# A perceiver block on eight cores: fold ahead of the last scores, fp16 update gate, remainder by TensorE, paired turns, late requests for experts 0 to 3

## The chip, the cores and the metric

The kernel runs on the 8 cores of one Trainium2 chip, one batch element on each core, with no exchange between them. The metric is the device time in microseconds (us) of the slowest core. Cores 0 to 3 are one die, 4 to 7 the other. A core has a matmul engine (TensorE, PE in the profile; PEld is its weight load), VectorE (DVE), ScalarE (ACT), GpSimd (POOL) and SyncE (SP), whose queue asks for nearly all loads.

## The reference, cut to what matters

Per core x is 64 x 256 and the context 1601 x 256. Three stages each add to x:

```python
# 1: slot attention, three iterations on slots = layernorm(x)
sn = rmsnorm(slots, slot_norm_w)
scores = (sn @ Wq.T) @ (rmsnorm(ctx, input_norm_w) @ Wk.T).T * SCALE
attn = softmax(scores, axis=-2); attn = attn / (attn.sum(-1) + EPS)
slots = gru_cell(attn @ (rmsnorm(ctx) @ Wv.T), slots, wih, whh, bih, bhh)
#   r, z = sigmoid(...); n = tanh(xn + r * hn); h' = (1 - z) * n + z * h
# 2: attention, 16 heads, keys of 64, with contextual positions
P = minimum(reverse_cumsum(sigmoid(sim)), 63)
w = P - floor(P)
sim = sim + w * E[ceil(P)] + (1 - w) * E[floor(P)]        # E = q @ pos_emb
# 3: 8 experts, 2 per token, all computed and weighted
hidden = silu(x @ gate[e]) * (x @ up[e]);  out += share[e] * hidden @ down[e]
```

## The kernel before

Everything is written for single engines, each with its own list of instructions in order, joined by semaphores. The order in a list is the order of the code.

**Iterations.** Tokens of the context lie on partitions in 13 tiles, in three parts of 4, 4 and 5 tiles. In the first iteration PE turns the context in pairs of tiles (`turn_context`), VectorE makes the low fp16 halves (`low_context`, L1236), and PE computes the scores part by part (`scores(s, k)`, L630), each product as three fp16 products of high and low halves. Ahead of the last part PE waits for the last low half. Behind it comes `fold_values(e)` (L676): `wv` times `wihT` in fp32, so that the update's gates can be taken from the attention directly; it writes two pairs of banks, one of which held the row scale, the other the first part's scores. ScalarE (`high_ih`, L438, L439) and VectorE (L1274, L1276) make fp16 halves of the result. Then PE makes the update (L789), VectorE divides it (`take_update`, L1200), PE transposes it (L832) and computes the GRU gates: the state's share by `gate_of_state(s, gate)` (gate 0 reset, 1 update, 2 candidate), in fp32 with `whhT` in iteration 0 (L757) and in fp16 halves `whh16` later; the update's share by `gates_of_update` (L630). `whh16` is made by rows c: `high_hh(c)` on ScalarE (L433), `low_state_weights(c)` on VectorE (L1207). ScalarE also scales the projection weights of stage 2 (`scale_weights`, L458, 1024 columns) in its free places, and takes the row scale from PSUM (`take_rb`, L452). `new_state` ends an iteration; it signals `h_ready`.

**Positions.** VectorE makes `pos` (the negated cumulative sum) and integer shifts, and picks each token's table entry by five conditional copies by bits 32 to 2 (`shift_pick`, L1386), ScalarE copying the remaining part of the table in between (`move`, L573). `even` is the whole even shift as int16; `rest` (L1351) makes the remainder `fr = -even - pos`, in two halves of 4 head pairs. `drops` and `neighbours` (L1406, L1408) weigh the difference to the neighbouring entries by the positive or negative part of the remainder, and PE adds the picked entry and both neighbours to the scores with the identity (L895). Idle matmuls (L637) are put in where PE would wait.

**Experts.** For each expert PE computes `up` (L970), ScalarE and VectorE make the hidden values `hid` of 64 tokens x 512, PE transposes them (`turn_hidden`, L978, two transpositions), ScalarE copies them (`take_hidden`, L608), and `down` (L987) adds to the output. Three ups run ahead. up and down work on halves of 64 columns of the array, the transpositions on the whole. Weights of experts 0 to 3 have room of their own (`gu_early`, `dn_early`), those of 4 to 7 take the place of others (L312 to L325). An expert is 1.5 MB, and up waits for both its loads.

Of the kernel before, what the change touches and what calls it, by code (L numbers as in the profile page):

```python
# [26 lines left out]
P = 128  # L27
# [12 lines left out]
def perceiver_program(nc, d, shapes):  # L40
# [15 lines left out]
    with ExitStack() as ctx:  # L56
# [118 lines left out]
        def over(words, dt=F32):  # L175
# [37 lines left out]
        hidT = over(2 * C * P).rearrange("p (k c n) -> p k c n", k=2, c=C)  # L213
# [22 lines left out]
            up_full th_done sg_done hid_done hT_full hT_done down_done y_done mask_made step""".split()  # L236
# [12 lines left out]
         up_full, th_done, sg_done, hid_done, hT_full, hT_done, down_done, y_done, mask_made, step) = (S[n] for n in names)  # L249
# [24 lines left out]
        Y = bank[:, 4, 0:P]  # L274

        UPS = 3
        UP = [bank[:, k, :] for k in range(UPS)]
        HT = [bank[:, 3 + k, 0:C * P] for k in range(2)]
# [16 lines left out]
        def _(sp):  # L295
# [114 lines left out]
        def _(act):  # L410
# [72 lines left out]
            for s in range(ITERS):  # L483
# [18 lines left out]
                else:  # L502
                    high_query(s)
                    take_rb(s)
# [27 lines left out]
                if s == 0:  # L532
                    high_hh(1)
# [4 lines left out]
                if s == 0:  # L538
                    scale_weights(0)
# [66 lines left out]
            def take_hidden(e):  # L606
                act.wait_ge(hT_full, e + 1)
                act.activation(hidT[:, e % 2].rearrange("p c n -> p (c n)"), HT[e % 2], ACT.Copy).then_inc(hT_done, 1)  # L608

            for e in range(E):  # L610
# [7 lines left out]
                if e > 1:  # L618
                    take_hidden(e - 2)
            take_hidden(E - 2)  # L620
            take_hidden(E - 1)


        @block.tensor
        def _(pe):
# [42 lines left out]
            def fold_values(e):  # L668
# [4 lines left out]
                pe.wait_ge(sc_read, 1)  # L673
                for out, g0, g1 in ((FOLD[e][0], 0, 512), (FOLD[e][1], 512, G)):
                    for o in range(C):
                        last = pe.matmul(out, wv[:, o, e * P:(e + 1) * P], wihT[:, o, g0:g1],  # L676
                                         start=(o == 0), stop=(o == C - 1))
                last.then_inc(ih_full, 1)
# [59 lines left out]
            def gate_of_state(s, gate):  # L738

                out, to, b0, wide = GATES[gate]  # L740
                if s == 0:
# [3 lines left out]
                    pe.wait_ge(h_ws_done, 1)  # L745
                else:
                    pe.wait_ge(hh_lo, C)
# [4 lines left out]
                for g in range(C):  # L752
                    col = (b0 + g) * P
                    if s == 0:
# [38 lines left out]
            for s in range(ITERS):  # L793
# [14 lines left out]
                if s == 0:  # L808
# [82 lines left out]
            pe.wait_ge(picked, 7)  # L891
            idle(3, 6)
# [82 lines left out]
            def turn_hidden(e):  # L975
                pe.wait_ge(hid_done, e + 1)
                for j in range(C):
                    last = pe.transpose(HT[e % 2][:, j * P:(j + 1) * P], hid[:, e % 2, j * P:(j + 1) * P], ident)  # L978
                last.then_inc(hT_full, 1)

            def down(e):

                pe.wait_ge(hT_done, e + 1)
                for f in range(F // P):
                    h, j = divmod(f, C)
                    for c in range(C):
                        last = pe.matmul(OUT[c * N:(c + 1) * N], hidT[:, e % 2, j, h * N:(h + 1) * N], dn_of(e)[:, f, c],  # L987
# [13 lines left out]
            for e in range(E):  # L1001
                if e + UPS < E:
                    up(e + UPS)
                if e + 1 < E:
                    turn_hidden(e + 1)
                down(e)


        @block.vector
        def _(dve):  # L1010
# [194 lines left out]
            def low_state_weights(c):  # L1205
                dve.wait_ge(hh_hi, c + 1)
                dve.scalar_tensor_tensor(whh16[:, 1, c], whhT[:, c], WS, whh16[:, 0, c], ALU.mult,  # L1207
                                         ALU.subtract).then_inc(hh_lo, 1)

            def new_state(s):  # L1210
# [5 lines left out]
                if s == 0:  # L1216
                    low_state_weights(1)
# [26 lines left out]
            for s in range(ITERS):  # L1244
# [10 lines left out]
                low_query(s)  # L1255
                if s == 0:
# [22 lines left out]
                if s == 0:  # L1279
                    low_state_weights(0)  # L1280
                new_state(s)


# [64 lines left out]
            def rest(g):  # L1348

                dve.wait_ge(mask_made, 3)  # L1350
                return dve.scalar_tensor_tensor(fr[:, hv[g]], even[:, hv[g], 0:N], -1.0, pos[:, hv[g]], ALU.mult,  # L1351
                                                ALU.subtract)

# [36 lines left out]
            half(0, rest)  # L1390
            half(1, rest)
# [7 lines left out]
            def drops(g):  # L1399
                dve.wait_ge(picked, end + g + 1)  # L1400
                return dve.tensor_tensor(drop[:, hv[g], 1:], tab[:, 0, hv[g], 0:N], tab[:, 0, hv[g], 1:], ALU.subtract)

            def neighbours(g):

                dve.wait_ge(half_step[g], half_steps[g])
                dve.scalar_tensor_tensor(toward[:, 0, hv[g]], fr[:, hv[g]], 0.0, drop[:, hv[g], 0:N], ALU.max,  # L1406
                                         ALU.mult).then_inc(up_done, 1)
                dve.scalar_tensor_tensor(toward[:, 1, hv[g]], fr[:, hv[g]], 0.0, drop[:, hv[g], 1:], ALU.min,  # L1408
# [139 lines left out]
```

## Time and profile before

| what | us |
|---|---|
| median of 3 runs (127.75 to 130.56) | 128.01 |
| the profiled execution, time | 127.58 |
| its span, core 3, the slowest | 125.8 |
| spans of the 8 cores | 122.9 to 125.8 |
| PE busy in the span | 112.4 |
| VectorE busy | 73.1 |
| ScalarE busy | 56.1 |
| last state ready, core 3 | 66.1 |
| first product of the experts, core 3 | 98.5 |

The times of the trace are counted from the start of the span. An L number is a line of the kernel before. PEclk in a row of stretches is the granted TensorE clock as a share of 2.4 GHz: 0.5 is the lower level of 1.2 GHz. A row of the timeline begins with the start and the duration; the bracket at its end is how long the engine had idled and what released it. A fp32 matmul appears as two records. DMA landing is counted from the issue.

### The profile page before, as it was taken

To read this page: it belongs to the slowest core of one execution; us is meant where nothing else is said; L and a number is where in the kernel's file an instruction comes from. 1 tells how busy PE (TensorE), PEld (TensorE's weight loads), DVE (VectorE), ACT (ScalarE), POOL (GpSimd) and SP (SyncE) were. 2 spreads that over 40 slices of the span, in tenths; PEclk is the share of its full clock that TensorE was granted. 3 is DMA by queue.
4 is the path that set the end of the run, shared out by engine and by line. 5 is a ranking of instruction groups with operands and counts; after the bars stand their busy time and mean duration, and the time that the engine had idled before them with its cause. 6 is when DMAs were issued, how large, how long until landed. Compare 5 with 4: busy or idle time off the path is not lost.

```text
span 125.8 us, 3237 instructions; the slowest of 8 cores (122.9 to 125.8 us)
## 1 busy us (share of the span) xinstructions
PE 112.4 (89%) x1299; PEld 71.8 (57%) x1299; DVE 73.1 (58%) x256; ACT 56.1 (45%) x177; POOL 20.7 (16%) x31
## 2 busy tenths in 40 slices
PE   6999964999989699896989999949799999999992
PEld 2547844559958685595654693417283424555571
DVE  5176697684583964669465239998715584222200
ACT  4004899865444993279930234360620124222220
POOL 4013156400003029220671000000001000000000
PEclk9999997799999999999999999999999999999999
DMA  3789999999999998100005999999000000000000
GB/s 82 130 263 257 330 388 315 323 283 302 335 345 320 322 330 313 60 5 0 5 0 169 285 272 272 340 292 363 20 0 0 5 0 0 0 0 0 8 0 21
DMA packets 4927, 21.24 MB, mean 169 GB/s; under 512 B 942, under 2 KB 1457, under 8 KB 3505
## 3 DMA queue, kind: packets, MB, share of 16 engines
q1 hardware_dynamic: 4767, 20.78, 52.6%
q10 hardware_dynamic: 146, 0.26, 0.7%
q8 instruction: 10, 0.16, 0.5%
q14 instruction: 4, 0.03, 0.1%
HBM read 20.97 MB, written 0.07 MB: 167 GB/s over the span
## 4 chain that ended last, share of the span: by engine, by line
PE 52%; issue 25%; DVE 17%; ACT 2%; POOL 1%; POOLq 0%; DVEq 0%
PE bank L970 11%; PE bank L637 7%; PE bank L987 6%; PE bank L630 6%; PE bank L789 6%; PE bank L676 5%; PE bank L978 2%; PE bank L757 2%; DVE e L1114 2%; DVE mx L1120 2%; PE bank L658 2%; DVE arena L1236 1%; DVE e L1161 1%; PE bank L719 1%; PE bank L666 1%
## 5 line engine op out<-in xcount | busy, mean ns | idle before, releaser
L637 PE MATMUL bank<-idle 128*128 128x512 f16 x104 | 28.5, 411 | 3.4 <-DVE arena L1386 1.7
L637 PEld LDWEIGHTS bank<-idle 128*128 128x128 f16 x104 | 10.1, 107 | 15.6 <-issue 4.5
L472 ACT ACTIVATE e<-e,shift,rinv 128x64 f32<-128x64 f32 x31 | 13.3, 429 | 1.0 <-DVE shift L1127 1.0
L789 PE MATMUL bank<-arena,e 128*64 128x129 f32 x156 | 9.7, 276 | 2.2 <-DVE e L1161 2.2
L630 PE MATMUL bank<-q,arena 128*128 128x64 f16 x234 | 8.8, 199 | 2.7 <-DVE arena L1236 2.6
L789 PEld LDWEIGHTS bank<-arena,e 128*64 128x64 f32 x156 | 8.5, 136 | 3.3 <-DVE e L1161 3.0
L357 POOL TENSOR_TENSOR aqk<-aqk 128x1024 f16<-128x1024 f32 x4 | 8.4, 2127 | 11.7 <-ACT aqk L464 5.9
L630 PEld LDWEIGHTS bank<-q,arena 128*128 128x128 f16 x234 | 8.0, 102 | 3.5 <-DVE arena L1236 3.1
L614 ACT ACTIVATE arena<-bank 128x256 f32<-128x256 f32 x8 | 3.1, 384 | 15.4 <-PE bank L970 15.4
L1461 DVE SCALAR_TENSOR_TENSOR arena<-arena,bank 128x256 f32<-128x256 f32 x8 | 3.4, 419 | 10.7 <-ACT arena L614 10.7
L350 POOL TENSOR_TENSOR ln_r<-ln_var,minus_half 128x1 f32<-128x1 f32 x3 | 1.7, 554 | 35.2 <-DVE ln_var L1029 35.2
L970 PE MATMUL bank<-gu_early,arena 128*64 128x512 f32 x32 | 7.3, 597 | 0.0
L676 PE MATMUL bank<-arena 128*128 128x512 f32 (+1 forms) x16 | 6.2, 544 | 0.0
L630 PE MATMUL bank<-h,arena 128*128 128x64 f16 x108 | 4.9, 193 | 1.2 <-DVE h L1226 0.9
L472 ACT ACTIVATION_READ_ACCUMULATOR e<-e,shift,rinv 128x1 f32 x31 | 5.8, 187 | 0.0
L630 PEld LDWEIGHTS bank<-h,arena 128*128 128x128 f16 x108 | 4.1, 98 | 2.6 <-DVE h L1226 1.9
L1114 DVE TENSOR_TENSOR e<-bank,rb 128x256 f32<-128x256 f32 (+1 forms) x7 | 3.1, 446 | 3.5 <-ACT rb L452 2.4
L1236 DVE TENSOR_TENSOR arena<-bank,arena 128x512 f16<-128x512 f32 (+1 forms) x7 | 4.4, 647 | 1.2 <-ACT arena L418 1.2
L390 POOL TENSOR_TENSOR hr<-hms,minus_half 64x1 f32<-64x1 f32 x3 | 1.6, 546 | 19.3 <-DVE hms L1091 19.3
L676 PEld LDWEIGHTS bank<-arena 128*128 128x128 f32 x16 | 3.3, 216 | 2.5 <-issue 2.4
L1161 DVE TENSOR_TENSOR e<-e,rw 128x256 f32<-128x256 f32 (+2 forms) x12 | 4.5, 375 | 0.4
L573 ACT ACTIVATE arena<-arena 128x132 f32<-128x132 f32 (+3 forms) x8 | 2.6, 372 | 4.6 <-DVE arena L1386 4.6
(201 smaller groups left out, 218.7 us busy)
## 6 DMA issues: line engine op xcount, KB each, us to landing
gu_early<-in_gu SPq DMA_DIRECT2D x4, 1024.0 KB, 23.1
aqk<-in_aqk SPq DMA_DIRECT2D x1, 2048.0 KB, 19.0
dn_early<-in_dn SPq DMA_DIRECT2D x4, 512.0 KB, 24.3
aqk<-in_gu SPq DMA_DIRECT2D x2, 1024.0 KB, 10.7
arena<-in_gu SPq DMA_DIRECT2D x2, 1024.0 KB, 13.8
arena<-in_ctx_main SPq DMA_DIRECT2D x3, 516.0 KB, 9.6
av<-in_av SPq DMA_DIRECT2D x1, 1024.0 KB, 21.0
wo<-in_wo SPq DMA_DIRECT2D x1, 1024.0 KB, 22.3
```

What stands on the lines that cost most here:

```text
L357: pool.tensor_tensor(aqk16[:, w, 1, c], aqk32[:, w, c], aqk16[:, w, 0, c], ALU.subtract).then_inc(aw_lo, 1)
L472: ins = act.activation(e32[:, t], e32[:, t], ACT.Exp, scale=rinv[:, t:t + 1], bias=shift[:, t:t + 1], accum_out=sm[:, t:t + 1])
L630: ins = pe.matmul(out, stat(a, c), mov(b, c), start=(first and i == 0), stop=(last and i == len(todo) - 1))
L637: pe.matmul(bank[:, b, :], idle16[:, 0:P], idle16[:], start=True, stop=True)
L676: last = pe.matmul(out, wv[:, o, e * P:(e + 1) * P], wihT[:, o, g0:g1], start=(o == 0), stop=(o == C - 1))
L789: last = pe.matmul(U[c * N:(c + 1) * N], e32[:, t], X[:, t, c], start=(t == 0), stop=(t == MT - 1))
L970: last = pe.matmul(UP[e % UPS][h * N:(h + 1) * N], x3T[:, c * N:(c + 1) * N], gu_of(e)[:, c, h].rearrange("p g n -> p (g n)"), start=(c == 0),
L987: last = pe.matmul(OUT[c * N:(c + 1) * N], hidT[:, e % 2, j, h * N:(h + 1) * N], dn_of(e)[:, f, c], start=(e == 0 and f == 0), stop=(e == ...
L1114: dve.tensor_tensor(e32[:, t0:t1], SC[k], rb[:].unsqueeze(1).broadcast_to([P, t1 - t0, N]), ALU.mult).then_inc(sc_read, 1)
L1161: dve.tensor_tensor(e32[:, t0:t1], e32[:, t0:t1], bc(rw[:, t0:t1]), ALU.mult).then_inc(a_done, 1)
L1236: dve.tensor_tensor(XT16[:, 1, :, t0 * P:t1 * P], XTP[g], XT16[:, 0, :, t0 * P:t1 * P], ALU.subtract).then_inc(XT_lo, 1)
L1461: dve.scalar_tensor_tensor(sg[:, e % 2], th[:, e % 2], 1.0, UP[e % UPS][:, 0:FH], ALU.add, ALU.mult).then_inc(sg_done, 1)
```

## The change

1. The first third of the fold, `fold_values(0, 0)`, is issued between the last `turn_context` and the last `scores`; it no longer waits for `sc_read`.
2. `whh16` is made by gate in place of by row, in the order update, reset, candidate, and the update gate of iteration 0 uses it in fp16. The copies, and a `scale_weights`, change their places in ScalarE's and VectorE's lists.
3. The remainder is computed by PE from `pos` and a float copy of `even` that ScalarE makes; its sign is turned. ScalarE's copy of the values moves ahead of the first moves.
4. Hidden values are transposed in pairs of experts, (0,1), (2,3), (4,5), then 6 and 7 singly; `hidT` holds four experts, and a turn follows a down.
5. All loads of experts 0 to 3 wait for `h_ready` of the last state, and with them those behind.

```diff
@@ sync
             for e in range(E):
-                if e == LATE:
+                if e == 0:
+                    sp.wait_ge(h_ready, ITERS + 1)
+                elif e == LATE:
                     sp.wait_ge(aw_lo, 2 * C)
-                elif e == LATE + 1:
-                    sp.wait_ge(h_ready, ITERS + 1)
                 elif e == LATE + 3:
                     sp.wait_ge(k_proj, 2)
@@ scalar
-            def high_hh(c):
+            def high_hh(gate):
+                g0 = gate * D
                 act.wait_ge(in_whh, 16)
-                act.activation(whh16[:, 0, c], whhT[:, c], ACT.Copy, scale=WS).then_inc(hh_hi, 1)
+                act.activation(whh16[:, 0, :, g0:g0 + D], whhT[:, :, g0:g0 + D], ACT.Copy, scale=WS).then_inc(hh_hi, 1)
...
                     high_query(s)
+                    if s == 1:
+                        scale_weights(0)
                     take_rb(s)
...
                         high_ih(c)
-                    high_hh(0)
+                    high_hh(1)
...
                 act.activation(u16[:, 0], T, ACT.Copy).then_inc(u_hi, 1)
                 if s == 0:
-                    high_hh(1)
+                    high_hh(0)
...
                 if s == 0:
-                    scale_weights(0)
+                    high_hh(2)
...
+            act.wait_ge(v_proj, 1)
+            act.activation(v32, VP, ACT.Copy).then_inc(v_taken, 1)
             for g in range(2):
                 move(g, 0)
-            act.wait_ge(v_proj, 1)
-            act.activation(v32, VP, ACT.Copy).then_inc(v_taken, 1)
+            act.wait_ge(mask_made, 3)
+            act.activation(fr, even[:, :, 0:N], ACT.Copy).then_inc(even_cast, 1)
...
-                if e > 1:
-                    take_hidden(e - 2)
-            take_hidden(E - 2)
-            take_hidden(E - 1)
+                if e in (2, 4, 6):
+                    take_hidden(e // 2 - 1)
+            take_hidden(3)
+            take_hidden(4)
@@ tensor
+                    if gate == 1:
+                        pe.wait_ge(hh_lo, 1)
...
-                    if s == 0:
+                    if s == 0 and gate != 1:
...
                     turn_context(6)
+                    fold_values(0, 0)
                     scores(s, 2)
-                    fold_values(0)
-                    fold_values(1)
+                    pe.wait_ge(sc_read, 1)
+                    fold_values(0, 1).then_inc(ih_full, 1)
+                    fold_values(1, 0)
+                    fold_values(1, 1).then_inc(ih_full, 1)
...
             idle(3, 22)
-            pe.wait_ge(picked, 7)
-            idle(3, 6)
+            pe.wait_ge(even_cast, 1)
+            pe.matmul(REST, ident, pos, start=True, stop=False)
+            pe.matmul(REST, ident, fr, start=False, stop=True).then_inc(rest_made, 1)
+            idle(3, 2)
+            pe.wait_ge(picked, 8)
+            idle(3, 3)
...
-            def turn_hidden(e):
-                pe.wait_ge(hid_done, e + 1)
-                for j in range(C):
-                    last = pe.transpose(HT[e % 2][:, j * P:(j + 1) * P], hid[:, e % 2, j * P:(j + 1) * P], ident)
+            def turn_hidden(k):
+                pe.wait_ge(hid_done, turns[k][-1] + 1)
+                for i, e in enumerate(turns[k]):
+                    for j in range(C):
+                        last = pe.transpose(HT[k % 2][:, (i * C + j) * P:(i * C + j + 1) * P],
+                                            hid[:, e % 2, j * P:(j + 1) * P], ident)
...
                     up(e + UPS)
-                if e + 1 < E:
-                    turn_hidden(e + 1)
                 down(e)
+                if e in (1, 3):
+                    turn_hidden((e + 1) // 2)
+                elif e in (4, 5):
+                    turn_hidden(e - 1)
@@ vector
-            def low_state_weights(c):
+            def low_state_weights(gate):
+                dve.wait_ge(hh_hi, (2, 1, 3)[gate])
...
-                if s == 0:
-                    low_state_weights(1)
...
                 low_query(s)
+                if s == 1:
+                    low_state_weights(2)
...
                 take_update(s)
                 if s == 0:
+                    low_state_weights(1)
+                new_state(s)
+                if s == 0:
                     low_state_weights(0)
-                new_state(s)
...
             for g in range(2):
                 shift_pick(0, g)
-            half(0, rest)
-            half(1, rest)
...
-                dve.scalar_tensor_tensor(toward[:, 0, hv[g]], fr[:, hv[g]], 0.0, drop[:, hv[g], 0:N], ALU.max,
+                dve.wait_ge(rest_made, 1)
+                dve.scalar_tensor_tensor(toward[:, 0, hv[g]], REST[:, hv[g]], 0.0, drop[:, hv[g], 0:N], ALU.min,
...
                 if e > 1:
-                    dve.wait_ge(hT_full, e - 1)
+                    dve.wait_ge(hT_full, turn_of[e - 2] + 1)
```

## Rows read from the trace of the kernel before

**Rows 1.** Spans and mean granted TensorE clock, one core of each die
```profile
core 3: 125.8 us, clock 0.986
...
core 4: 122.9 us, clock 1.000
```

**Rows 2.** Core 3 by stretch: us, busy PE PEld DVE ACT POOL, clock, DMA share, GB/s
```profile
18.50:20.50 2.00, 0.00 (x0) 0.00 (x0) 1.95 (x6) 1.96 (x9) 1.94 (x3) 0.96 0.99 329
...
20.50:23.80 3.30, 3.26 (x32) 2.41 (x33) 1.84 (x6) 3.02 (x16) 1.69 (x3) 0.51 0.99 330
```

**Rows 3.** Core 4 by stretch, columns as in Rows 2
```profile
17.00:19.00 2.00, 0.06 (x1) 0.00 (x0) 1.97 (x6) 1.91 (x9) 1.92 (x4) 1.00 1.13 383
```

**Rows 4.** Chain that ended last, core 3: start us, us, what
```profile
20.54 1.78 PE bank L630 x30
...
22.32 6.02 PE bank L676 x16
...
32.47 0.12 PE bank L832
...
34.46 0.89 PE bank L757 x8
...
35.35 0.36 PE bank L630 x12
```

**Rows 5.** Timeline, core 3, first iteration: start us, us, what, idle before
```profile
22.23 1.20 POOL L367 TENSOR_TENSOR rinv<-ms_eps,minus_half 128x5 f32<-128x5 f32 x1
...
28.38 0.69 ACT L438 ACTIVATE arena<-bank,iw_ws 128x512 f16<-128x512 f32 x1 [1.13 <-PE bank L676]
...
31.40 0.17 DVE L1200 RECIPROCAL rden<-bank 128x1 f32<-128x1 f32 x1 [0.79 <-PE bank L789]
...
33.14 0.95 DVE L1207 SCALAR_TENSOR_TENSOR arena<-arena 128x768 f16<-128x768 f32 x1
...
39.73 0.22 ACT L452 ACTIVATE rb<-bank 128x64 f32<-128x64 f32 x1 [1.34 <-PE bank L719]
```

**Rows 6.** Timeline, core 3, the table of positions, DVE, ACT and PE
```profile
80.55 0.76 DVE L1351 SCALAR_TENSOR_TENSOR arena<-arena 128x256 f32<-128x256 int16 x2
...
80.92 0.58 ACT L578 ACTIVATE arena<-bank 128x512 f32<-128x512 f32 x1
...
82.50 0.74 DVE L1386 COPY_PREDICATED arena<-arena 128x228 f32<-128x228 int16 x2
...
83.95 1.47 PE L637 MATMUL bank<-idle 128*128 128x512 f16 x6 [1.73 <-DVE arena L1386]
...
85.26 2.98 PE L895 MATMUL bank<-arena,const 128*128 128x256 f32 x12
```

**Rows 7.** Chain that ended last, core 3, the experts
```profile
98.53 5.20 PE bank L970 x24
...
112.18 0.37 PE bank L978 x2
...
112.55 1.03 PE bank L987 x16
```

**Rows 8.** Issues on SyncE's queue, core 3: start us, us of issue
```profile
6.20 0.77 SPq L305 DMA_DIRECT2D arena<-in_wihT  x1
...
65.58 0.43 SPq L325 DMA_DIRECT2D aqk<-in_dn  x1
...
73.89 0.67 SPq L325 DMA_DIRECT2D aqk<-in_dn  x1
```

**Rows 9.** DMA view: KB each, us from those issues to landing
```profile
arena<-in_wihT SPq DMA_DIRECT2D x1, 768.0 KB, 11.6
...
aqk<-in_dn SPq DMA_DIRECT2D x1, 512.0 KB, 8.3
...
aqk<-in_dn SPq DMA_DIRECT2D x1, 512.0 KB, 15.5
```

**Rows 10.** Core 3 under expert loads, columns as in Rows 2
```profile
72.00:75.00 3.00, 3.00 (x106) 2.95 (x103) 0.92 (x5) 0.77 (x3) 0.00 (x0) 1.00 1.02 265
```

More of the change, by code:

```diff
@@ L212, in perceiver_program @@
         hid = over(2 * FH).rearrange("p (k n) -> p k n", k=2)
-        hidT = over(2 * C * P).rearrange("p (k c n) -> p k c n", k=2, c=C)
+        hidT = toward.rearrange("p k t n -> p (k t n)").rearrange("p (k c n) -> p k c n", k=4, c=C)
         in_x, in_wqk, in_cols, in_iw, in_wv, in_wih, in_whh = (
@@ L235, in perceiver_program @@
             o_full y_full x3T_done logits_full e2_in e2_out
-            up_full th_done sg_done hid_done hT_full hT_done down_done y_done mask_made step""".split()
+            even_cast rest_made up_full th_done sg_done hid_done hT_full hT_done down_done y_done mask_made step""".split()
         S = {n: sem(n) for n in names}
@@ L248, in perceiver_program @@
          aT_done, o_full, y_full, x3T_done, logits_full, e2_in, e2_out,
-         up_full, th_done, sg_done, hid_done, hT_full, hT_done, down_done, y_done, mask_made, step) = (S[n] for n in names)
+         even_cast, rest_made, up_full, th_done, sg_done, hid_done, hT_full, hT_done, down_done, y_done, mask_made, step) = (S[n] for n in names)
         heads_done = [sem(f"heads_done{g}") for g in range(2)]
@@ L274, in perceiver_program @@
         Y = bank[:, 4, 0:P]
+        REST = bank[:, 1, :].rearrange("p (t n) -> p t n", n=N)
         UPS = 3
         UP = [bank[:, k, :] for k in range(UPS)]
-        HT = [bank[:, 3 + k, 0:C * P] for k in range(2)]
+        HT = [bank[:, 3 + k, 0:2 * C * P] for k in range(2)]
+        turns = ((0, 1), (2, 3), (4, 5), (6,), (7,))
+        turn_of = [k for k, pair in enumerate(turns) for _ in pair]
         OUT = bank[:, 5, 0:P]
@@ L605, in _, with take_hidden @@
             act.activation(x3T, T, ACT.Copy).then_inc(x3T_done, 1)
-            def take_hidden(e):
-                act.wait_ge(hT_full, e + 1)
-                act.activation(hidT[:, e % 2].rearrange("p c n -> p (c n)"), HT[e % 2], ACT.Copy).then_inc(hT_done, 1)
+            def take_hidden(k):
+                act.wait_ge(hT_full, k + 1)
+                e0, many = turns[k][0] % 4, len(turns[k])
+                act.activation(hidT[:, e0:e0 + many].rearrange("p k c n -> p (k c n)"), HT[k % 2][:, 0:many * C * P],
+                               ACT.Copy).then_inc(hT_done, 1)
             for e in range(E):
@@ L666, in spread_input_scale, with fold_values @@
                 pe.matmul(IW, ones[0:1], iw_one[:], start=True, stop=True).then_inc(iw_spread, 1)
-            def fold_values(e):
+            def fold_values(e, part):
                 pe.wait_ge(in_wv, 16)
@@ L672, in fold_values @@
                 pe.wait_ge(rb_ready, 1)
[L673 to L678, printed above, removed]
+                g0, g1 = ((0, 512), (512, G))[part]
+                for o in range(C):
+                    last = pe.matmul(FOLD[e][part], wv[:, o, e * P:(e + 1) * P], wihT[:, o, g0:g1],
+                                     start=(o == 0), stop=(o == C - 1))
+                return last
             def query(s, passes, ready):
@@ L745, in gate_of_state @@
                     pe.wait_ge(h_ws_done, 1)
+                    if gate == 1:
+                        pe.wait_ge(hh_lo, 1)
                 else:
-                    pe.wait_ge(hh_lo, C)
+                    pe.wait_ge(hh_lo, 3)
                 for part in range(2):
@@ L986, in down @@
                     for c in range(C):
-                        last = pe.matmul(OUT[c * N:(c + 1) * N], hidT[:, e % 2, j, h * N:(h + 1) * N], dn_of(e)[:, f, c],
+                        last = pe.matmul(OUT[c * N:(c + 1) * N], hidT[:, e % 4, j, h * N:(h + 1) * N], dn_of(e)[:, f, c],
                                          start=(e == 0 and f == 0), stop=(e == E - 1 and f == F // P - 1))
```

16 lines of the change are left out of this document (6 added, 10 removed).

## Prediction

> **What bounds the kernel now.** I read the spans and clocks of all cores first, then the chain that ended last, then the timelines of single engines around each place the diff touches, and last the loads. The slowest core is core 3, 2.9 us behind core 4 [rows 1]. The chain on both is the same; core 3 loses 1.4 us before 13 us, where the change does nothing, and about 1.5 us in one place that it does touch. There the granted clock is 0.51 from 20.5 to 23.8 us, after a stretch of 2.0 us in which PE has no matmul at all [rows 2]; core 4 has the same hole and keeps 1.00 [rows 3]. The chain after it is PE nearly throughout: the last scores (1.78 us), the fold of the value weights (6.02), the update, the transposition at 32.47, and the update gate in fp32 (0.89) [rows 4]. Later the chain is VectorE and PE by turns in each iteration, VectorE in the table of positions, and PE without a pause over the experts [rows 7]. The experts' loads are waited for by nobody, so what counts for them is how much room they have.
>
> The sum is made for core 3, in the profiled execution: 127.58 us, its span of 125.8 and 1.78 around it. The median of the runs shown is 128.01, 0.43 more; the forecast is put on the median.
>
> **Fold ahead of the last scores.** The fold has 3072 moving columns, 1024 of them in the part moved. Its 6.02 us [rows 4] hold some 1.5 us at half clock, so at full clock it is 5.3, and the moved third 1.7 to 1.8. The hole runs from 18.50 to 20.54: 2.04 us [rows 2, 4]. The part needs the input weights, issued at 6.20 and landed 11.6 later, at 17.8 [rows 8, 9], so it starts at 18.5 and is through by 20.3, before the scores can start. It no longer waits for the first scores to be read; it writes a bank whose row scale has been read by then. On cores that reach the hole a microsecond earlier the weights may land up to 0.6 late and push the last scores by 0.3; GpSimd's power for those rows, which ends at 23.43 on core 3 [rows 5], is then still behind them, so I cost it at nothing.
>
> What comes next is not PE. Half of the hole's gain would be lost if only the order changed, as VectorE has to make the low halves of the folded weights before it may take the update: it sat idle only 0.79 us ahead of the reciprocal at 31.40, so it was free at 30.6. But ScalarE's second copy had waited 1.13 for the fold [rows 5], so that work moves up by 1.13, to 29.5. If the clock stays whole, the scores take about 1.0 in place of 1.78 and the softmax behind them moves up by 0 to 0.7; I take 0.4, because GpSimd's power (23.43) is late next. That puts the reciprocal at 29.1, and reciprocal, scaling and hand-over take 0.55, so the transposition is at 29.7 in place of 32.47: 2.8 us. PE's own path (scores to 21.6, 3.5 of fold, 3.0 of update, 1.1 of the reset gate's state part) ends at 29.2 and is hidden. If the clock falls as before, PE's path binds: of the fold only 1.7 has left, and the gain is 1.7 to 1.9. On core 4, at whole clock before and after, it is 1.2 to 1.3.
>
> Does the clock stay whole? The row shows a fall at the end of 2.0 us without a matmul, on one die and not on the other [rows 2, 3]; after the change at most 0.3 us of that hole is left. I take it that it does.
>
> The Trainium skill, "TensorE: Matmul & The Clock Gate", Part 1, says that half rate is the default state and activity releases it; by that the filled hole keeps the clock, and the sum is the one with 2.8, while a fall brought on by something else would leave 1.9.
>
> **fp16 update gate.** On the chain, 8 records of fp32 (0.89) become 12 of fp16, whose price stands in the same chain (0.36) [rows 4]: 0.53 us. Its weights need ScalarE's high half (ahead of the update, while ScalarE idles) and VectorE's low half, two thirds of the 0.95 row [rows 5], some 0.65, ahead of the state's products: it follows the low half of the update at once and ends while PE still works on the reset and candidate gates. The low half of 0.95 between candidate and keep goes, and was hidden behind the update gate. Moved on: the reset gate's low half behind the new state, 0.65 in an idle stretch of 0.7 before the mean square is read (cost 0 to 0.05); the third one after the low query of the next iteration, and ScalarE's scaling of 1.05 us there, ahead of the row scale, for which ScalarE had waited 1.34 [rows 5]. All are hidden; if the covers were gone they would cost 0.1 to 0.3. Range of the term: 0.3 to 0.55.
>
> **Remainder by TensorE.** VectorE's two steps (0.76) [rows 6] leave. ScalarE gets a cast of 512 columns; the nearest row is its value copy of the same size, 0.58, which moves to an earlier idle stretch. The cast delays the move that feeds the pick of 82.50 [rows 6] by 0.15 at most if it takes 0.58, so VectorE gains 0.6 (0.3 if the cast takes 0.9). PE's two products of 512 columns in fp32 are 4 records, 1.7 us by the fold's rate; they start at 82.2 when the idle matmuls end, where PE had stood still for 1.73 [rows 6], and end at 83.9; VectorE wants them at 85.2. Then 2 and 3 idle matmuls end at 85.0, and only then do the table entries enter the scores, at 85.26 before [rows 6]. So PE is late next: its entries end at 85.9, and the first neighbours' product, which had waited for VectorE until 86.3, starts there. Gain 0.44 (0.2 to 0.6). Reading the remainder from PSUM is hidden in the 0.16 by which VectorE leads.
>
> **Paired turns.** PE's stretch of the experts is ups of 1.73, downs of 1.03 and turns of 0.37 [rows 7]. Two transpositions are 0.21 of streaming (128 columns are a quarter of a 512-column record pair), so a turn pays 0.16 to begin and the down behind it 0.17 to begin. Eight turns become five: 3 x 0.33 = 1.0 us. The first pair needs the second expert's hidden values, which VectorE ends at 5.0 us after 98.53; the three ups end at 5.2 [rows 7], so 0.2 of room. Walking the order: the last up starts behind 7 ups (12.0), 4 downs without a beginning (3.4) and 3 turns of pairs (0.16 + 0.43 + 0.17 each), 17.7 us after the first up in place of 18.15, every hidden value is ready at least 1 us ahead of its turn, and ScalarE's larger copies (0.58) end before their downs. If the first pair stood, 0.1 to 0.3 would be lost: 0.7 to 1.0.
>
> The Trainium skill, "TensorEngine Tiling (Array Packing)", Key Properties, says that a change of tiling mode drains the engine. By that a longer turn costs the drain once more, 0.33 for each of five; were the cost one of each transposition, the gain would be nil.
>
> **Experts 0 to 3 asked for late.** The queue on SyncE now holds all experts behind the last state, 66.1 us. In the trace the first of the late ones landed at 73.9 and the fourth at 89.4 [rows 8, 9], so 8.7 us after the first request (0.4 ahead of the row's) and then 5.17 each (304 GB/s). Eight then land by 8.7 + 7 x 5.17 = 44.9 us after the state. The last up starts 32.0 + 17.7 = 49.6 us after it: 4.7 to spare; expert 0 lands 23 us ahead of its use, expert 4 11 us. The early stretch loses 6.3 MB of loads; nothing in the chain waited for loads queued behind them, and the chain's second iteration, with loads on, is as long as the third without them, so I cost that at 0. The cover is gone below 5.84 us an expert, or 269 GB/s; the lowest stretch of 3 us has 265 [rows 10].
>
> **Sum.** 2.8 + 0.53 + 0.44 + 1.0 = 4.8 us: 122.8 against 127.58, on the median 123.2.
>
> **The rivals.** (1) The clock falls anyway, or falls elsewhere: 1.9 + 0.53 + 0.44 + 1.0 = 3.9, 124.1. For it: one die keeps its clock through the same hole, so the hole alone doesn't decide. (2) The start is luckier too: core 3's 1.4 us before 13 us are in no step of the change, and core 4 hasn't got them; then 121.7 to 122. (3) The hidden moves cost: queues of ScalarE and VectorE are late by some tenths each and half of the gain is left, 125.6. (4) Loads end the experts a little late: at the 265 GB/s of [rows 10] an expert takes 5.9 and the last is 0.7 late, at 250 it is 2.5 late, 123.9 to 125.7. (5) Slower than before: the same mechanism with a rate that falls under eight loads in a row beside PE's reading. The last up would have to start 4.8 us late, which is 6.5 us an expert, 240 GB/s; at 225 GB/s it is 130. Against it: loads ran at 330 GB/s beside the last scores [rows 2]. (6) The paired turns give nothing: 124.2.
>
> **How the numbers follow.** Forecast 0.55; rival 1 0.15; 2 0.08; 3 0.06; 4 0.07; 5 0.03; 6 0.06. The likeliest case gives 123.2. The range reaches from rival 2 to the better half of 3 and 4: 121.7 to 125.2. About 2%, 2.6 us, is what a measurement of this kernel tells from no change: faster by that is below 125.4. That is the forecast, 1, 2, 6 and half of 3 and 4: 0.90; within 2%: 0.07; slower: 0.03.
>
> **What would show it.** Right: four fold records before the last scores and a granted clock of 1.00 there on every core; the reciprocal bound by VectorE; z's state part at 0.36; PE's first neighbour product without a wait; 17.7 us from the first up to the last; no up waiting for a load, the last one landing 45 us after the state. Wrong: an up released by a load; a fall of the clock; a wait of the first pair on VectorE; the move of the first table waiting behind the cast.

## The result, and the profile of the changed kernel

The changed kernel took 0.9705 of the time before, with a 95% interval of 0.968 to 0.9729. On the median of 128.01 that is 124.2 us, 3.8 us less. Forecast were 123.2 and 4.8 less. In a second comparison the same kernel gave 124.21, ratio 0.9709 (0.9668 to 0.9751), and the profile shown here is of one of its executions (124.16 us). In 5 of the 8 executions of the changed kernel in the first comparison, in none of the 4 in the second and in a few of the kernel before, cores of one die had a lower granted clock (0.81 over the experts on two cores of the first profile) and the time was 2 to 8% longer, and such executions are in no ratio.

Two of its cores, by span and granted clock:

```profile
core 2: 121.9 us, clock 1.000
...
core 6: 122.4 us, clock 0.986
```

The stretch of the first fall, core 2, columns as in [rows 2]:

```profile
18.50:20.50 2.00, 1.96 (x6) 0.65 (x5) 1.97 (x6) 1.82 (x9) 1.92 (x4) 1.00 1.04 347
20.50:23.80 3.30, 3.02 (x37) 2.30 (x38) 2.16 (x8) 3.25 (x16) 1.93 (x3) 1.00 0.88 310
```

The hole of [rows 2] is filled, and the clock is 1.00 on all eight cores there. The chain of waits of core 2, as in [rows 4, 7]:

```profile
35.77 1.13 POOL hr L393
36.95 0.45 PE bank L729 x2
...
95.59 5.20 PE bank L990 x24
100.79 0.59 PE bank L999 x4
101.37 1.87 PE bank L990 x8
103.24 0.87 PE bank L1009 x16
...
113.21 1.87 PE bank L990 x8
...
115.95 0.37 PE bank L999 x2
116.32 1.02 PE bank L1009 x16
```

And its timeline, to be laid beside [rows 5, 6]:

```profile
18.58 1.88 PE L686 MATMUL bank<-arena 128*128 128x512 f32 x4
...
29.27 0.16 DVE L1224 RECIPROCAL rden<-bank 128x1 f32<-128x1 f32 x1
...
29.87 0.33 PE L847 MATMUL bank<-const,upd 128*128 128x128 f32 x1 [0.39 <-DVE upd L1225]
...
35.77 1.12 POOL L393 TENSOR_TENSOR hr<-hms,minus_half 64x1 f32<-64x1 f32 x1 [12.11 <-DVE hms L1115]
35.82 0.67 DVE L1232 SCALAR_TENSOR_TENSOR arena<-arena 128x512 f16<-128x512 f32 x1
36.95 0.43 PE L729 MATMUL bank<-const,hr 64*128 64x64 f32 x2 [0.53 <-POOL hr L393]
37.42 0.22 ACT L456 ACTIVATE rb<-bank 128x64 f32<-128x64 f32 x1 [0.98 <-PE bank L729]
...
78.60 0.61 ACT L587 ACTIVATE arena<-arena 128x512 f32<-128x512 int16 x1
79.75 1.02 PE L908 MATMUL bank<-arena,const 128*128 128x512 f32 x2
...
82.54 2.77 PE L915 MATMUL bank<-arena,const 128*128 128x256 f32 x12
```

L393 is GpSimd's power for the state's row scale, L1232 the low halves of a gate's state weights, L729 the product that spreads the row scale over the partitions. In the second iteration the power takes 1.12 us; in the kernel before it took 0.54 to 0.55 in all three. The same place in the kernel before, core 3:

```profile
38.66 0.54 POOL L390 TENSOR_TENSOR hr<-hms,minus_half 64x1 f32<-64x1 f32 x1 [15.24 <-DVE hms L1091]
...
39.26 0.43 PE L719 MATMUL bank<-const,hr 64*128 64x64 f32 x2
```

PE, which before had its query's product (L630) to work on until the power was there, now stands still for 0.53. On core 6 the clock goes down right behind that pause; stretches of one microsecond, same columns:

```profile
36.00:37.00 1.00, 0.47 (x7) 0.30 (x3) 0.17 (x1) 0.12 (x1) 0.58 (x1) 1.00 0.07 16
37.00:38.00 1.00, 1.00 (x24) 1.00 (x24) 0.61 (x2) 0.90 (x2) 0.60 (x1) 0.63 0.00 0
38.00:39.00 1.00, 1.00 (x24) 1.00 (x21) 0.93 (x4) 0.80 (x4) 0.01 (x1) 0.50 0.00 0
39.00:40.00 1.00, 1.00 (x22) 1.00 (x19) 0.28 (x2) 1.00 (x6) 0.00 (x0) 0.50 0.00 0
40.00:41.00 1.00, 1.00 (x25) 1.00 (x24) 1.00 (x3) 0.45 (x3) 0.00 (x0) 0.66 0.00 0
```

The starts of five GpSimd instructions cut the span into stages that can be compared between cores and kernels: the three powers of the states' row scales, then the last state's and the attention's row statistics. Worked out from the timeline's GpSimd rows:

| us | first power starts | first to second power | second to third | third to last state's | to the attention's | to the end |
|---|---|---|---|---|---|---|
| before, core 3 | 12.74 | 25.92 | 14.42 | 15.39 | 27.96 | 29.37 |
| before, core 4 | 11.30 | 24.42 | 14.50 | 15.40 | 27.94 | 29.34 |
| changed, core 2 | 12.98 | 22.79 | 15.00 | 15.40 | 27.32 | 28.41 |
| changed, core 6 | 12.66 | 22.79 | 15.80 | 15.39 | 27.36 | 28.40 |
| forecast less | 0 | 3.33 | 0 | 0 | 0.44 | 1.0 |
| core 3 to core 6 less | 0.08 | 3.13 | -1.38 | 0 | 0.60 | 0.97 |

The last row adds up to 3.4, the difference of the two spans (125.8 and 122.4). In sum the forecast gains came, 4.7 of 4.8; 1.38 was lost in a stage for which the forecast had nothing. Counted by these two profiled executions the forecast is 1.4 too good, counted by the medians 1.0: the profiled execution before was 0.43 under its median, which the forecast added back, and the changed one is at its median.

### The profile page after: what moved, and what is told of

It reads as the page before. It is cut to its first block, busy times and chain, and to the rows that moved or that the text cites. A ratio compares the mean times of both kernels' runs of the same rounds, so it can differ in the third digit from the quotient of the medians.

```text
span 125.0 us, 3250 instructions; the slowest of 8 cores (120.0 to 125.0 us)
## 1 busy us (share of the span) xinstructions
PE 114.2 (91%) x1306; PEld 73.5 (59%) x1306; DVE 72.3 (58%) x255; ACT 56.3 (45%) x176; POOL 21.5 (17%) x31
## 4 chain that ended last, share of the span: by engine, by line
PE 45%; issue 24%; DVE 18%; ACT 7%; POOL 3%; POOLq 0%; DVEq 0%; ACTq 0%
PE bank L990 13%; PE bank L641 8%; PE bank L1009 7%; PE bank L648 5%; PE bank L801 4%; ACT e L476 3%; PE bank L999 2%; ACT aqk L426 2%; PE bank L669 1%; DVE e L1185 1%; POOL hr L393 1%; DVE arena L1299 1%; DVE e L1138 1%; DVE arena L1259 1%; PE bank L729 1%
## 5 line engine op out<-in xcount | busy, mean ns | idle before, releaser
L648 PE MATMUL bank<-idle 128*128 128x512 f16 x103 | 27.2, 398 | 1.6 <-DVE idle L1072 1.2
L1481 DVE SCALAR_TENSOR_TENSOR arena<-arena,bank 128x256 f32<-128x256 f32 x8 | 3.4, 419 | 11.6 <-ACT arena L625 11.6
L641 PEld LDWEIGHTS bank<-q,arena 128*128 128x128 f16 x234 | 8.6, 106 | 1.8 <-DVE arena L1259 1.2
L990 PE MATMUL bank<-gu_early,arena 128*64 128x512 f32 x32 | 7.9, 638 | 0.0
L641 PE MATMUL bank<-h,arena 128*128 128x64 f16 x120 | 5.5, 195 | 1.2 <-DVE h L1249 0.9
L641 PEld LDWEIGHTS bank<-h,arena 128*128 128x128 f16 x120 | 4.7, 100 | 2.7 <-DVE h L1249 1.9
L1009 PEld LDWEIGHTS bank<-dn_early,arena 128*64 128x64 f32 x64 | 4.5, 157 | 2.9 <-issue 2.9
L686 PE MATMUL bank<-arena 128*128 128x512 f32 (+1 forms) x16 | 5.6, 495 | 0.5 <-issue 0.5
L1498 DVE SCALAR_TENSOR_TENSOR arena<-arena,bank 128x256 f32<-128x256 f32 x8 | 3.8, 481 | 2.1 <-PE bank L999 1.9
L618 ACT ACTIVATE arena<-bank 128x512 f32<-128x512 f32 (+1 forms) x5 | 2.6, 512 | 5.3 <-PE bank L999 5.3
L1009 PE MATMUL bank<-dn_early,arena 128*64 128x128 f32 x64 | 4.9, 305 | 0.0
```

The source lines that it names most:

```text
L641: ins = pe.matmul(out, stat(a, c), mov(b, c), start=(first and i == 0), stop=(last and i == len(todo) - 1))
L648: pe.matmul(bank[:, b, :], idle16[:, 0:P], idle16[:], start=True, stop=True)
L686: last = pe.matmul(FOLD[e][part], wv[:, o, e * P:(e + 1) * P], wihT[:, o, g0:g1], start=(o == 0), stop=(o == C - 1))
L990: last = pe.matmul(UP[e % UPS][h * N:(h + 1) * N], x3T[:, c * N:(c + 1) * N], gu_of(e)[:, c, h].rearrange("p g n -> p (g n)"), start=(c == 0),
L1009: last = pe.matmul(OUT[c * N:(c + 1) * N], hidT[:, e % 4, j, h * N:(h + 1) * N], dn_of(e)[:, f, c], start=(e == 0 and f == 0), stop=(e == ...
L1481: dve.scalar_tensor_tensor(sg[:, e % 2], th[:, e % 2], 1.0, UP[e % UPS][:, 0:FH], ALU.add, ALU.mult).then_inc(sg_done, 1)
```

## The experiments

In each, the median of the kernel's executions is given with its ratio to the kernel before on the same chip. A core counts as fallen when its mean granted clock is 0.99 or less.

**The changed kernel once more.**

> The changed kernel once more, beside the kernel before on the same chip, so that the next ones can be compared with it. Both theories: 0.97 of the kernel before, some 3.8 us less; GpSimd's power of the second iteration takes 1.12 us against 0.55 in the first and the third.

124.21, ratio 0.9709 (0.9668 to 0.9751). In 14 of 32 core spans of its timed executions the clock fell; those have a median of 121.45, the others 120.4. The spans of the others reach 121.9 as well, because on some cores the first power starts 1.2 to 1.7 us later than on the rest. This is the base for what follows.

**The power first.**

```diff
                 low_query(s)
                 if s == 1:
+                    dve.wait_ge(hr_ready, 2)
                     low_state_weights(2)
```

> The changed kernel, where VectorE makes the candidate gate's low half only once GpSimd has made the power of the second iteration. Theory A (the two read SBUF at the same time, and the power is stretched by it): the power is back at 0.55 us, row scale, scores and everything behind it come 0.55 us earlier, 0.5 to 0.6 us less than the changed kernel. Theory B (GpSimd's first operation after some 12 us of rest is slow, whatever runs beside it; in the kernel before it had rested 15 us and took 0.54): the power stays at 1.12 us and the time too. Theory C (the power is shorter, but VectorE's copy now ends late and holds the first read of the scores): power 0.55, gain under 0.3 us.

123.19, ratio 0.9645 (0.961 to 0.9679), 1.0 less than the changed kernel. Timeline of core 7:

```profile
35.47 0.54 POOL L393 TENSOR_TENSOR hr<-hms,minus_half 64x1 f32<-64x1 f32 x1 [12.10 <-DVE hms L1115]
...
36.07 0.43 PE L729 MATMUL bank<-const,hr 64*128 64x64 f32 x2
```

The power is back at 0.54, PE's row scale has no idle time in front of it, and second to third power is 14.42 again on all eight cores. Only 1 of 32 cores fell, so the wait gave back 0.58 everywhere and most falls as well. ScalarE's scaling, which the change had moved to the same place, still runs beside the power (35.09 to 36.14), so it is not what had slowed it. By the time alone this version is 0.8% ahead of the changed kernel, with intervals that overlap a little; the stage, 0.58 shorter on every core, is what shows the gain.

**The power slowed in the kernel before.** A VectorE operation of 512 columns that computes nothing needed, at the same place: with two inputs in SBUF in the second iteration, with one in the third.

```diff
                 low_query(s)
+                if s == 1:
+                    link(dve.scalar_tensor_tensor(spare[:], whhT[:, 0, 0:512], WS, whh16[:, 0, 0, 0:512], ...))
+                elif s == 2:
+                    link(dve.tensor_scalar(spare[:], whhT[:, 0, 0:512], WS, None, ALU.mult))
```

> The kernel before with one more VectorE operation of 512 columns behind the low query, beside GpSimd's power: in the second iteration one with two inputs in SBUF (the kind of the low half), in the third one with a single input in SBUF. Theory A (sharing of SBUF by the two engines): the power takes some 1.1 us in the second iteration; in the third it is either stretched too, by less, or not, which tells whether two inputs are needed. Theory B (rest ahead of it, or place): the power stays at 0.55 in both. The order of the rests is the same as before.

One execution, 128.74 against 127.94. Timeline of core 3:

```profile
37.55 1.12 POOL L391 TENSOR_TENSOR hr<-hms,minus_half 64x1 f32<-64x1 f32 x1 [15.37 <-DVE hms L1092]
37.59 0.67 DVE L1258 SCALAR_TENSOR_TENSOR spare<-arena 128x512 f16<-128x512 f32 x1
...
52.61 0.86 POOL L391 TENSOR_TENSOR hr<-hms,minus_half 64x1 f32<-64x1 f32 x1 [2.48 <-DVE hms L1092]
52.65 0.41 DVE L1261 TENSOR_SCALAR spare<-arena 128x512 f16<-128x512 f32 x1
```

The power is longer by 0.58 beside an operation of 0.67, by 0.32 beside one of 0.41: most of VectorE's operation each time. That GpSimd is slow for want of a rest, or after a long one, falls: it had idled 15.4 and 2.5 us. For how long it is blocked, this agrees with the Trainium skill, "SBUF — State Buffer", section "SBUF: two separate sides": VectorE and GpSimd share a pair of ports, an operation with two SBUF inputs takes it for its whole length, and the other engine is blocked until it ends. The page gives the pair to whichever of the two starts first. In these rows the power starts 0.04 to 0.05 ahead of VectorE's operation and is still the one that is stretched, so the start in the profile doesn't tell who gets it. For one input the page has the same only in a two-port mode; the 0.41, against 0.67 for as many columns, speaks for such a mode but doesn't prove it. The runs show that the power is stretched when such an operation runs beside it; that the ports are the reason is the page's account, which no run here separates from another conflict in SBUF.

**The pause filled, the power as slow as ever.**

```diff
                 if s and k == 0:
+                    if s == 1:
+                        idle(1, 2)
                     spread_scale(s)
```

> The changed kernel with two idle matmuls (some 0.43 us) on PE ahead of the row scale of the second iteration, where PE stands still for 0.53 us because GpSimd's power takes 1.13; the power stays as slow, and the row scale comes no earlier. In the changed kernel the granted clock falls to half for some 3.3 us just behind that pause, on 14 of 32 cores, whose spans are 1 us longer (median 121.45 against 120.4), and 1 of 32 where the power takes 0.55. Theory A, that this pause makes the clock fall there: at most 3 of 32 cores fall, whole cores stay at 120.4, and the time is that of the run with the quick power plus 0.58 or a little less, 123.5 to 123.8, ratio 0.966 to 0.9685. Theory B, that the fall has to do with something else that the slow power moves, or with chance: 10 or more of 32 cores fall and the time is the changed kernel's, 124.2, ratio 0.971.

123.17, ratio 0.9625 (0.9544 to 0.9706). Timeline of core 0:

```profile
35.77 1.12 POOL L393 TENSOR_TENSOR hr<-hms,minus_half 64x1 f32<-64x1 f32 x1 [12.12 <-DVE hms L1117]
...
36.26 0.60 PE L648 MATMUL bank<-idle 128*128 128x512 f16 x2
36.95 0.43 PE L729 MATMUL bank<-const,hr 64*128 64x64 f32 x2
37.31 1.75 PE L641 MATMUL bank<-q,arena 128*128 128x64 f16 x54
```

The power still takes 1.12 and second to third power is 15.00 on every core, but of 32 cores none fell, against 14. This is not a matter of the chip: three versions below that keep the pause ran on the same chip as this one, and 15, 11 and 14 of their 32 cores fell. In the profiles of the five versions with the hole filled and the pause kept, 19 cores are fallen, and 18 of them have their loss in this stage: it is 15.75 to 16.07 there, against 15.0 on the cores whose clock is whole, one of them excepted (15.33). The nineteenth fell between 8 and 12 us. Whole cores stand where they stood (120.5 against 120.4). So the two losses are separate: 0.58 from the stretched power on every core, and 0.75 to 1.07 from the clock on a core that falls (0.80 on core 6), which needs PE's pause. The time came out under the 123.5 expected: to judge by the spans, no core had a late start in two of the four executions (122.54 and 122.60), and some had in the other two (123.74 and 123.88). With four executions the interval is 1.6% wide, and whether this version equals the one before isn't told by it; on whole cores it is 0.7 longer (120.5 against 119.8).

**Idle matmuls in the hole of the kernel before.**

```diff
                     turn_context(6)
+                    idle(7, 8)
                     scores(s, 2)
```

> The kernel before, with 8 idle matmuls (1.7 us) ahead of the last scores, in the place that the fold's first part takes in the changed one. Nothing of the work is moved. My theory (the hole lets the granted clock fall to half, filling it keeps it): granted clock of 1.00 from 17 to 24 us on all cores, last scores 1.05 us and fold 5.24 on all; a core that lost clock there gains 1.5 us, one that did not gains nothing; time of the slowest core 0.9 to 1.5 us less than before. Rival (the clock falls for another reason): clock and time as before on the same share of cores.

126.29, ratio 0.987 (0.9848 to 0.9891). All 32 cores keep the clock, where 50 of 64 fell in the kernel before on the same chip. Core 1 by stretch:

```profile
18.50:20.50 2.00, 1.80 (x9) 0.60 (x7) 1.97 (x6) 1.89 (x8) 1.92 (x4) 1.00 1.03 350
20.50:23.80 3.30, 3.17 (x37) 2.17 (x38) 2.17 (x9) 3.08 (x16) 1.78 (x3) 1.00 1.03 330
```

First to second power is 24.42 on all eight cores, as on core 4 of before: PE doing nothing of use in the hole is worth 1.5 us on a core that would have fallen. It costs the others nothing.

**The fold behind the last scores again**, in the changed kernel.

```diff
-                    fold_values(0, 0)
                     scores(s, 2)
                     pe.wait_ge(sc_read, 1)
+                    fold_values(0, 0)
```

> The changed kernel with the whole fold behind the last scores, all else kept. My theory: the hole and the half clock are back on some cores; the transposition of the update comes 1.2 us later on a core with a whole clock and 2.6 to 2.8 later on one that loses it, so the time is 1.2 to 2.8 us above the changed kernel. Rival (PE's order never counted, only the clock does): no loss on cores with a whole clock.

126.39, ratio 0.9876 (0.9859 to 0.9893), 2.2 longer than the changed kernel. Stretches of core 2 and of core 4:

```profile
18.00:20.00 2.00, 0.60 (x14) 0.60 (x15) 1.67 (x5) 2.00 (x11) 1.60 (x3) 0.89 0.93 326
20.00:23.40 3.40, 3.40 (x25) 2.13 (x23) 2.21 (x10) 2.90 (x15) 1.44 (x2) 0.56 1.02 345
...
18.00:20.00 2.00, 0.75 (x26) 0.75 (x27) 1.67 (x5) 2.00 (x11) 1.46 (x3) 1.00 1.08 382
20.00:23.40 3.40, 3.40 (x21) 2.10 (x18) 2.46 (x12) 3.18 (x17) 1.44 (x2) 1.00 0.95 306
```

25 of 32 fell. First to second power is 25.4 to 25.6 on fallen cores and 23.87 on the two that kept the clock, against 22.79: the order alone is worth 1.1, order and clock together 2.6 to 2.8.

**The update gate in fp32 again.**

```diff
-                    if gate == 1:
-                        pe.wait_ge(hh_lo, 1)
...
-                    if s == 0 and gate != 1:
+                    if s == 0:
```

> The changed kernel with the update gate's state part of the first iteration in fp32 again, on otherwise the same order; the fp16 halves are still made at the same places. Theory A, that these products stand on the chain behind the transposition with nothing else as late: 8 records at 0.89 us for 12 at 0.36, so 0.53 us longer than the changed kernel, 124.75, ratio 0.975. Theory B, that another wait of the same place hides part of it: 0.2 to 0.4 longer, 124.4 to 124.6, ratio 0.972 to 0.974.

124.57, ratio 0.9728 (0.9647 to 0.9808). The time alone separates little, as 14 of 32 cores fell behind the slow power here too. First to second power separates well: 23.32 to 23.34 on six of the eight cores in place of 22.79 (23.49 and 23.62 on the others), 0.54. Theory A holds.

**The remainder on VectorE again.**

The cast on ScalarE goes too, and PE has its six idle matmuls behind the seventh pick again.

```diff
-            pe.matmul(REST, ident, pos, start=True, stop=False)
-            pe.matmul(REST, ident, fr, start=False, stop=True).then_inc(rest_made, 1)
...
+            half(0, rest)
+            half(1, rest)
```

> The changed kernel, with only the remainder taken back: VectorE makes it in two steps of 0.38 us, ScalarE's cast goes, PE has six idle matmuls behind the seventh pick as before. The sum of the prediction gave this part 0.44 us (0.2 to 0.6); the stretch between the two row statistics became 0.62 shorter in the trace. Theory A, that the whole 0.62 belongs to this part: 0.6 us longer than the changed kernel, 124.8 where that one measured 124.2, ratio to the kernel before 0.976. Theory B, that some of it came from elsewhere and this part is worth what PE allows: 0.2 to 0.45 longer, 124.4 to 124.65, ratio 0.972 to 0.9745.

124.53, ratio 0.9712 (0.9653 to 0.9771). The stage between the last two row statistics is 27.95 on every core in place of 27.35, so the part is worth 0.60, theory A. The time of the slowest core, which depends on starts and falls, is 0.3 longer and its ratio the changed kernel's: it could not have told this.

**Single turns in the changed kernel.**

```diff
-        turns = ((0, 1), (2, 3), (4, 5), (6,), (7,))
+        turns = tuple((e,) for e in range(E))
```

(with the turn ahead of the down again)

> The changed kernel with eight single turns in the old order. My theory (a turn pays 0.33 us to begin and end whatever its length): PE's stretch from the first up to the last down is 24.9 us in place of 24.07, the time 0.8 to 1.0 above the changed kernel. Rival (the cost goes with each transposition): no difference.

125.12, ratio 0.9765 (0.9735 to 0.9794), 0.9 longer than the changed kernel. Chain of core 5:

```profile
103.55 0.37 PE bank L999 x2
103.92 1.02 PE bank L1009 x16
104.94 1.72 PE bank L990 x8
```

From the first up to the end of the span it is 27.2 to 27.3 on all cores, in place of 26.3 to 26.4. A pair's turn takes 0.59 and the down that follows an up takes 0.87, where a single turn takes 0.37 and the down behind it 1.02. So what is saved is the beginning, paid once for each change between turns and other products and not for each transposition.

**The order of the requests**, first in the changed kernel with the old order, then in the kernel before with the new one.

```diff
-                if e == 0:
+                if e == LATE:
+                    sp.wait_ge(aw_lo, 2 * C)
+                elif e == LATE + 1:
                     sp.wait_ge(h_ready, ITERS + 1)
-                elif e == LATE:
-                    sp.wait_ge(aw_lo, 2 * C)
```

> The changed kernel with the requests for experts 0 to 3 back in their old place; only the loads of 4 to 7 wait. My theory (late requests cost nothing, since the last load lands well ahead of its use): span and time as the changed kernel within 0.2 us on cores whose granted clock is whole in both. Rival (eight loads in a row hold something up, instruction fetch or PE's reading of SBUF): the stretch from the first product of the experts to the last is shorter than 24.07 us, by 0.3 us or more. The end of PE's work at the same clock decides.

> The kernel before with the late requests alone. My theory: same as before, ratio 0.998 to 1.002 where the clock is whole; the last load lands 45 us after the last state, 5 us before the last up. Rival: the early stretch gains something from the missing 6.3 MB of loads (first iteration shorter by 0.2 us or more), or the experts lose by the loads beside them (longer than 24.97 us).

124.51, ratio 0.9726 (0.9683 to 0.9768), and 127.77, ratio 0.9993 (0.9969 to 1.0016). Asking late costs nothing and gives nothing. With the old order, core 0's stages are 22.83, 15.00, 15.40, 27.35 and 28.43, the changed kernel's. The last load in the changed kernel, core 2, its issue and its row of the DMA view (us from issue to landing):

```profile
82.39 1.37 SPq L328 DMA_DIRECT2D aqk<-in_dn  x1
...
aqk<-in_dn SPq DMA_DIRECT2D x1, 512.0 KB, 24.5
```

It lands at 106.9, and the last up, which needs it, starts at 113.21.

**The power first and fewer idle matmuls.** The wait of the version with the power first, and two idle matmuls ahead of the table's entries in place of five.

```diff
-            idle(3, 2)
+            idle(3, 1)
             pe.wait_ge(picked, 8)
-            idle(3, 3)
+            idle(3, 1)
```

> The changed kernel with two edits: VectorE waits for GpSimd's power ahead of the low halves of the candidate gate, as in the run that measured 123.19, and three idle matmuls fewer stand ahead of the table's entries in PE's list (2 in place of 5). In the trace of that run PE ran idle matmuls until 80.76 us while the last pick had ended at about 80.5, and VectorE waited 0.30 for the product behind them. Theory A, that PE is the late one there: 0.1 to 0.3 us less than 123.19, 122.9 to 123.1, ratio 0.962 to 0.964. Theory B, that VectorE's own list decides and nothing comes of it: 123.2, ratio 0.9645. Theory C, that PE's granted clock falls where it now stands still: 123.7 or more.

123.53, ratio 0.9658 (0.9601 to 0.9715). The stage between the last two row statistics is 27.34 to 27.37, as before. The table's entries start earlier, and then PE waits; core 1:

```profile
80.02 1.13 PE L915 MATMUL bank<-arena,const 128*128 128x256 f32 x4
81.32 2.00 PE L915 MATMUL bank<-arena,const 128*128 128x256 f32 x8 [0.18 <-DVE arena L1427]
```

VectorE's own list decides, theory B: the three idle matmuls had cost nothing. The time, 0.3 longer than with the power first alone, doesn't separate the two; the intervals overlap almost wholly.

## Why the prediction came 1.0 us short

**The step that failed** stands in the part on the fp16 gate: the third low half "after the low query of the next iteration", of which it says "All are hidden". The prediction asked only whether VectorE and ScalarE had idle time there, and they had. It didn't ask what another engine does in those 0.67 us. GpSimd's power runs beside it, is on the chain, and became 0.58 longer; behind PE's pause the clock fell on some cores, 0.75 to 1.07 more on each. The bound it gave for lost covers, 0.1 to 0.3, was of the wrong kind: a delay of the moved work, not of its neighbour. The experiments with the power first, with the load beside the power and with the pause filled show both parts. What holds the power back is shown as far as that VectorE's operation does it; the shared ports are argued from the page.

**Fold ahead and the clock.** The clock stays whole at that place, and the reciprocal is bound by VectorE as forecast: its low halves end at 29.3 and PE's products wait for it. Forecast 2.8 on core 3; the stage gave 3.13 with the gate's 0.54 in it, so 2.6. The transposition ended at 32.59 on core 3 and at 30.20 on core 2, whose first power starts 0.24 later, 2.63 earlier; the 32.47 that the sum started from is where only its last 0.12 begins in the chain. On cores whose clock was whole before it is 1.1, forecast 1.2 to 1.3. PE started the part at 18.58 (forecast 18.5). That the filled hole is what keeps the clock is shown by the idle matmuls in the hole, which move no work.

**fp16 update gate.** 0.54 by the experiment, forecast 0.53.

**Remainder.** 0.60, forecast 0.44. ScalarE's cast took 0.61 (0.58 assumed) and held up no move. I had PE's entries as late next; with three idle matmuls fewer the stage stayed the same, so PE cost none of VectorE's 0.6. The term was near for a reason that was wrong.

**Paired turns.** 0.93 to 0.97, forecast 1.0; first up to last up is 17.62, forecast 17.7, the first pair's turn follows the ups without a wait, and a pair's turn 0.59, as 0.16 + 0.43 said.

**Requests.** 0, as forecast. The last load landed 43.1 us after its first request (63.84 to 106.9) instead of 44.9, and the room was 6.3 us instead of 4.7.

**The rivals.** The result lies at rival 1's 124.1, "the clock falls anyway, or falls elsewhere". Its second half is what happened, but not its price: it took 0.9 off the fold, and the fold kept its gain. That the time agrees with this rival, and with rival 6, to 0.1 us is chance: neither had the stretched power, and the turns gave their gain. Rival 3 had hidden moves costing tenths each by late queues; no queue was late. Of the others, the loads and the turns, none showed, and the late start, rival 2, was there again on the slowest core (12.74 before, 12.66 after). The edit that mends the failed step gives ratio 0.9645 (0.961 to 0.9679), and the forecast, 0.9625, lies in that interval.

**Left open.** By what VectorE's operation holds up the power. And why the clock falls on some cores and not on others at the same pause. In the kernel before with the slowed power all eight cores had 15.05 from second to third power and none fell there, though PE stood still for the same 0.53; all eight had fallen at the hole some 17 us earlier. With the fold behind the scores the second place was spared too, on the two cores that had kept their clock as on the six that had not; yet in another of its executions four cores had a mean of 0.972, two falls' worth.

## What to carry to other kernels

Work moved into an engine's idle time isn't hidden by that alone: look at what its neighbours run in that window, above all at GpSimd on the chain while VectorE reads from SBUF, and most of all with two operands. A small loss can open a pause of PE and cost the clock as well, so look at every pause that a change opens, not only those it closes; here two idle matmuls closed the pause and eight the hole, at no cost. Where the slowest of eight cores sets the time, cut the span into stages at fixed instructions and compare those: most repeat within 0.05 us where the time scatters by 1.

## What the runs showed of the hardware

A power of 64 x 1 on GpSimd took 0.54 to 0.55 us alone, 0.86 beside a VectorE operation of 0.41 with one SBUF input, and 1.12 beside one of 0.67 with two. The granted clock fell to its lower level behind a hole of 2.0 us (0.51 over the next 3.3 us in [rows 2]) in the kernel before, where 50 of 64 cores have a mean under 0.99, and behind a pause of 0.53 (0.50 to 0.66 over the next 4 us on core 6) in the changed one, where 14 of 32 have. No core of 32 fell when idle matmuls filled the hole, and none of 32 when they filled the pause. The same pause was passed without a fall by all eight profiled cores of two versions, so it is not enough by itself. Between products on halves of the array's columns, one turn of two transpositions cost 0.37 and made the next down 1.02 in place of 0.87; a turn of four cost 0.59.
